# Attention averages of a two-layer graph kernel: the second group's halves of the partitions exchanged

## The diff under test

In `averages1` the graph b of group g now comes from partitions half b XOR g, and its average still goes to half b; before, source and destination were always the same half. The order of the products changes too: four neighbouring products now use the four combinations of source and destination half. To have the values and probabilities of group 1 in exchanged halves, ScalarE's copy of `h` for group 1 is made in two instructions, each of 64 partitions, from one half of the bank to the other half of `h`; VectorE takes group 1's values from that copy in SBUF and no longer from the bank. ScalarE's copy in later chunks also waits for VectorE to have read the buffer. The host orders the adjacency of the second layer to match.

```diff
                 if c >= 2:
                     act.wait_ge(s_ht, 2 * (c - 2) + g + 1)
+                    act.wait_ge(s_h_sb, 2 * (c - 2) + g + 1)
                 act.wait_ge(s_h, 2 * c + g + 1)
-                act.activation(h[c % 2][:, g, :], bank("h", c, g)[:, 0:D], ACT.Copy).then_inc(s_h_plain, 1)
+                if g == 0:
+                    act.activation(h[c % 2][:, g, :], bank("h", c, g)[:, 0:D], ACT.Copy).then_inc(s_h_plain, 2)
+                else:
+                    for b in range(2):
+                        act.activation(h[c % 2][half_of(1 - b), g, :], bank("h", c, g)[half_of(b), 0:D], ACT.Copy).then_inc(s_h_plain, 1)
...
-                dve.wait_ge(s_h_plain, 2 * c + g + 1)
-                dve.tensor_tensor(values[c][:, g, :, 0:DH1], bank("h", c, g)[:, 0:D].rearrange("p (a e) -> p a e", e=DH1),
+                dve.wait_ge(s_h_plain, 2 * (2 * c + g + 1))
+                plain = h[c % 2][:, g, :] if g == 1 else bank("h", c, g)[:, 0:D]
+                dve.tensor_tensor(values[c][:, g, :, 0:DH1], plain.rearrange("p (a e) -> p a e", e=DH1),
                                   b1_rep.rearrange("p (a e) -> p a e", e=DH1), ALU.add).then_inc(s_h_sb, 1)
...
-                pe.wait_ge(s_h_plain, 2 * c + g + 1)
+                pe.wait_ge(s_h_plain, 2 * (2 * c + g + 1))
                 flipped(bank("h_flip", c, g), lambda f: h[c % 2][:, g, piece(f)]).then_inc(s_ht, 1)
...
-                for cross in range(2):
-                    for head in range(H1):
-                        f, q = head // HEADS_PER_TILE, head % HEADS_PER_TILE
+                for head in range(H1):
+                    f, q = head // HEADS_PER_TILE, head % HEADS_PER_TILE
+                    for g in range(G):
                         for b in range(2):
-                            g = b ^ cross
-                            mm = pe.matmul(averages(c, g)[half_of(b), head, :], p1T[half_of(b), g, q // 2 * KT + f, q % 2, :],
-                                           values[c][half_of(b), g, head, :], start=True, stop=True)
+                            source = half_of(b ^ g)
+                            mm = pe.matmul(averages(c, g)[half_of(b), head, :], p1T[source, g, q // 2 * KT + f, q % 2, :],
+                                           values[c][source, g, head, :], start=True, stop=True)
                 mm.then_inc(s_pv1, 1)
...
+        in_place = edges.reshape(nodes, share // 4, 2, 2, nodes)
+        by_place = np.stack([in_place[:, :, 0], in_place[:, :, 1, ::-1]], axis=2).reshape(edges.shape)
```

More of the change, by code:

```diff
@@ L1448 @@
         shared = (columns, rows, gate_rows) + tuple(by_partition(w) for w in weights)
-        arrays = (first, x_rows, x_feat, by_head.reshape(2 * nodes, share * nodes), np.concatenate([edges, edges])) + shared
+        arrays = (first, x_rows, x_feat, by_head.reshape(2 * nodes, share * nodes), np.concatenate([by_place, by_place])) + shared
         in_maps.append({n: np.ascontiguousarray(a) for n, a in zip(INS, arrays)})
```

## What the kernel has to compute

```python
h = einsum('bnd,ade->bane', x, W)                    # 12 heads of 32
th = tanh(h)
attn = th @ w_src + swapaxes(th @ w_dst, 2, 3)       # 64 x 64 for each graph and head
attn = where(attn >= 0, attn, 0.2 * attn)
attn = softmax(where(adj, attn, -999.0), axis=-1)
feat_out = elu(einsum('banm,bame->bane', attn, h) + b)
gate = sigmoid(x @ H_w.T + H_b)
x = layernorm(x + gate * feat_out + (1 - gate) * x)
```

## Where the time went without the edit

| | us |
|---|---|
| time, median of 3 runs | 146.22 (146.06 to 146.39) |
| the profiled execution's own time | 145.98 |
| its span (slowest of 8 cores) | 144.1 |
| PE (TensorE matmul) busy | 127.9 (89%) |
| DVE (VectorE) busy | 103.0 (71%) |
| ACT (ScalarE) busy | 73.2 (51%) |
| POOL (GpSimd) busy | 61.5 (43%) |

### Profiler output for the unedited kernel

One profiled execution on the slowest core, in us unless ns is written; L12 is line 12 of the kernel. 1 busy time (PEld: TensorE's weight loads), 2 busy tenths in 40 slices (PEclk: granted clock), 3 DMA queues, 4 the chain that ended last, 5 costly groups with the idle time before them and its releaser, 6 DMA issues.

```text
span 144.1 us, 3768 instructions; the slowest of 8 cores (142.9 to 144.1 us)
## 1 busy us (share of the span) xinstructions
PE 127.9 (89%) x1504; PEld 120.7 (84%) x1504; DVE 103.0 (71%) x198; ACT 73.2 (51%) x156; POOL 61.5 (43%) x70
## 2 busy tenths in 40 slices
PE   5989799999999999998999999999899999997000
PEld 5979699999999989997799799998889998996000
DVE  0383824574326986759659898795999799998991
ACT  4366474714560455035433673973857289592500
POOL 8920045809992650169902034252004244424180
PEclk9999999999999999999999999999999999999555
DMA  3999999500000000000000000000001300002005
GB/s 90 248 296 249 314 354 330 223 2 0 5 0 0 7 5 0 5 0 0 13 19 0 5 14 14 5 0 0 18 14 27 116 0 2 5 0 114 0 0 218
DMA packets 4277, 9.75 MB, mean 68 GB/s; under 512 B 1106, under 2 KB 1940, under 8 KB 4260
## 3 DMA queue, kind: packets, MB, share of 16 engines
q1 hardware_dynamic: 4260, 9.51, 21.2%
HBM read 7.74 MB, written 1.77 MB: 66 GB/s over the span
## 4 chain that ended last, share of the span: by engine, by line
PE 66%; DVE 13%; DMA 8%; ACT 4%; issue 4%; SPq 2%; POOL 1%; POOLq 1%; ACTq 0%; DVEq 0%
PE bank L1106 14%; PE bank L1108 13%; PE bank L1107 13%; PE bank L1279 8%; PE bank L1123 8%; DMA cols<-columns 8%; DVE gate_bias L751 2%; PE bank L1204 2%; PE bank L1185 2%; PE bank L1256 2%; PE bank L1241 2%; DVE no_edge L845 1%; DVE x L831 1%; DVE stats L892 1%; ACT a L549 1%
## 5 line engine op out<-in xcount | busy, mean ns | idle before, releaser
L402 POOL TENSOR_TENSOR a<-a,max 128x768 f32<-128x768 f32 x8 | 12.4, 1556 | 18.7 <-DVE max L855 18.7
L374 POOL TENSOR_TENSOR s<-s,stat 128x768 f32<-128x768 f32 x4 | 5.9, 1474 | 17.7 <-DVE stat L801 17.7
L1279 PEld LDWEIGHTS bank<-h_and_values,p1T 64*64 64x64 f32 x384 | 11.5, 135 | 0.8 <-ACT p1T L559 0.4
L1279 PE MATMUL bank<-h_and_values,p1T 64*64 64x33 f32 x384 | 12.0, 220 | 0.0
L493 ACT ACTIVATE qT<-bank,cols 128x256 f32<-128x256 f32 x12 | 5.7, 476 | 11.7 <-PE bank L1108 11.1
L528 ACT ACTIVATE h_and_values<-bank 128x384 f32<-128x384 f32 x8 | 3.9, 490 | 11.7 <-PE bank L1108 11.7
L805 DVE TENSOR_REDUCE stat<-s 128x12 f32<-128x768 f32 x4 | 3.8, 953 | 7.6 <-ACT s L502 7.6
L1106 PE MATMUL bank<-xh,wq_hi 128*128 128x256 f32 x27 | 8.2, 303 | 1.0 <-DVE xl L764 1.0
L553 ACT ACTIVATE a<-a 128x768 f32<-128x768 f32 x8 | 6.8, 846 | 4.0 <-POOL a L402 4.0
L549 ACT ACTIVATE a<-bank 128x384 f32<-128x384 f32 x16 | 7.2, 500 | 3.2 <-PE bank L1256 3.2
L850 DVE COPY_PREDICATED_SCALAR a<-no_edge,masked_val 128x768 f32 x8 | 8.7, 1090 | 0.0
(11 more groups left out here) (146 smaller groups left out, 435.2 us busy)
## 6 DMA issues: line engine op xcount, KB each, us to landing
a<-first SPq DMA_DIRECT2D x3, 512.0 KB, 6.3
x_token<-x_tok SPq DMA_DIRECT2D x4, 384.0 KB, 15.8
x<-x_feat SPq DMA_DIRECT2D x3, 384.0 KB, 11.1
out<-z SPq DMA_DIRECT2D x3, 384.0 KB, 2.8
p1T<-wv SPq DMA_DIRECT2D x1, 576.0 KB, 9.7
h_and_values<-wf SPq DMA_DIRECT2D x1, 576.0 KB, 12.5
h_and_values<-w SPq DMA_DIRECT2D x1, 576.0 KB, 13.5
z<-hw_t SPq DMA_DIRECT2D x1, 576.0 KB, 16.7
```

The costliest lines, as they stand in the source:

```text
L374: pool.tensor_tensor(s0_blocks(c), s0_blocks(c), over_nodes(stat0[c % 2][:, 0, :], G * 2 * J0), ALU.subtract).then_inc(s_sub0, 1)
L402: pool.tensor_tensor(a1_blocks(c, part), a1_blocks(c, part), over_nodes(max1_blocks(c, part), OWN // 2), ALU.subtract).then_inc(s_sub1, 1)
L1279: mm = pe.matmul(averages(c, g)[half_of(b), head, :], p1T[half_of(b), g, q // 2 * KT + f, q % 2, :], values[c][half_of(b), g, head, :], st ...
```

## A guess before measuring

TensorE bounds up to about 99 us, then TensorE and VectorE are both nearly full and the end hangs on VectorE. Gains of 1.2 - 0.45 + 0.8 + 0.46 = 2.0 us gave 144.3 us, range 143.3 to 145.7.

## On the chip

The edit saved 1.3% of the run time.

| | before | after |
|---|---|---|
| time, median, us | 146.26 | 144.18 (143.64 to 145.27) |
| ratio to before | | 0.987 (95% interval 0.984 to 0.991) |
| profiled execution's own time, us | 145.98 | 145.27 |
| its span, slowest core, us | 144.1 | 143.5 (core 5) |
| median of its eight core spans, us | 143.65 | 141.5 |

The account below looks back on a forecast made before the run.

Parts of the forecast that it names:

- The size of a block: Averages blocks, 96 passes each: to fall from 2.99 to about 1.75 us, 1.2 us less, modelled on the first layer's scores.
- can gain only what it waits there: VectorE between the averages blocks: dense, so it gains only its waits of 1.77, 0.80 and 0.46 us.
- What the copies cost: Group 1's copy as two instructions, about 0.45 us each; last chunk's flip waits for it, so about 0.45 us given back.
- the addition to take its 0.54 us as before: VectorE's addition reading group 1 from SBUF: should take the same 0.54 us or so.
- 1.95 us early at the second block: Second gap: TensorE 1.95 us early, VectorE ready after its 0.80 us of slack, so another 0.8 us gained.
- the copies of the earlier chunks: ScalarE's split copies before the last chunk: lie beside other TensorE work and should cost little.
- 1.2 - 0.45 + 0.8 + 0.46 = 2.0 us: Whole gain: first gap, less the copy, plus second gap, plus the wait in front of the last block.
- The first term: First gap, where VectorE waited 1.77 us for the averages: gains 1.2 us from the shorter block.
- the second: Second term of the sum, at the last chunk's flip: about 0.45 us given back for group 1's split copy.

## Afterwards

### Why the prediction was right, and where its terms were off

**The main cause.** The gain of 2.1 us (146.26 to 144.18 us) comes from the order of the products over four source and destination quarters, which the exchanged halves of group 1 make possible: a chunk's 96 passes take 1.60 us in place of 2.99. With the new layout and the split copies kept, but the products put back into one group after the other, the block took 2.79 us and the kernel 146.36 us, as long as before (ratio 1.002, 0.999 to 1.004).

**The size of a block.** The prediction took the first layer's scores as the model, which already use four quarters, 48 passes in 0.93 us, and estimated 1.75 us. It was 1.60. Less the 0.22 us that one pass lasts, that is (1.60 - 0.22) / 96 = 14.4 ns for each pass; the scores have (0.93 - 0.22) / 48 = 14.8. So a row of the same kernel with the same quarters gave the pace, and taking the last pass's tail off first would have given 1.64 us. The Trainium skill, TensorEngine Tiling (Array Packing), Key Properties, says that different tiles can load weights and multiply in parallel; the trace agrees: 28.9 ns a pass over two quarters before, 14.4 over four.

**Four blocks save 5.6 us, the time falls by 2.1.** The prediction said that VectorE, nearly full from the first block on, can gain only what it waits there. That is what the traces show. Its waits for the averages were 1.77, 0.80 and 0.46 us and are now 0.40 us and none: 2.63 us won, of which it gave 0.47 us back in a new wait for the copies. The rest is idle time on TensorE, 1.84 us of it in front of the last block. With a third result buffer and only the first two blocks put back into one group after the other the kernel took 147.01 us, with only the last two put back 145.44 us on the same chip; were all blocks worth the same, the two times would be equal. Against the new order in all four, measured on another chip, the losses are about 2.1 and 0.6 us (ratios 0.997 and 0.987 against 0.983).

**What the copies cost: the right size by another path.** The prediction took 0.45 us for each half copy, as for the whole one, and took as much off the gain, because TensorE's flip of the last chunk already waited for that copy. The whole copy lasts 0.49 us in the trace of before; the half copies last 0.487 us each. TensorE's wait for the copy did grow, from 0.41 to 0.93 us, but this cost nothing that can be seen. The second block ended at 111.03 us and VectorE came to it only at 111.59, after a new wait of 0.47 us for the same copy, at its addition for group 1. Without that wait it would have come at about 111.12 us (an estimate from these rows), still behind the block. So the 0.47 us were lost on VectorE, by a wait that the prediction left out: it expected the addition to take its 0.54 us as before. By its own path the 0.45 us had no place as a term of the sum: it had TensorE 1.95 us early at the second block (1.2 + 1.2 - 0.45), which already holds them, and VectorE 1.2 + 0.8 = 2.0 us early, so the sum would have been 1.95 + 0.46 = 2.4 us. That the term stood in the sum all the same, and with the right size, was luck.

The Trainium skill, ScalarE: Activation LUTs, What ACT_TABLE_LOAD costs, gives for a 128-partition tile of N columns an activation with immediate scale and bias as 186 + 0.833 N ns. For N = 384 that would be 506 ns, an estimate by that page; the trace has 490 ns for 128 partitions and 487 for 64. In the chunk before, VectorE waited 0.67 us for the copy where it had waited 0.16, and its next wait for ScalarE shrank from 0.64 to 0.36 us. The first block began at 95.99 us against 96.15, no later than before, so the copies of the earlier chunks cost nothing that can be seen, as was forecast.

**The sum.** Predicted 1.2 - 0.45 + 0.8 + 0.46 = 2.0 us; measured on VectorE 1.37 - 0.47 + 0.80 + 0.46 = 2.16 us, beside 2.15 us between the median core spans (143.65 and 141.5). The first term was mis-sized by 0.17 us, from the block; the second was right for the wrong reason. Agreement to 0.01 us is chance: core 6 alone became 2.3 us shorter, part of which is that its first block began 0.16 us sooner. The time of the slowest core fell by 2.08 us.

**What it didn't foresee.** The last chunk's average reuses the buffer of chunk 1's result, and VectorE now reaches it sooner after that result goes out: before, 3.6 us lay between the end of the result (129.0 us) and the average (132.6 us); after, 3.1 us (127.1 and 130.2 us). Stores mostly land in 2.3 to 3.1 us, but one took 4.97 us and held a core for 1.98 us, and that execution took 145.27 us. A store as late would have held the kernel before too, for about 1.4 us (an estimate from these rows), so the smaller slack accounts for only some 0.5 us of it. With a third buffer the median stayed (143.73 against 143.78 us) and no core waited; that this narrows the spread is likely, not shown.

### What to carry to other kernels

When products are small enough for a quarter of TensorE's array, order them so that neighbours use all four pairs of source and destination halves, and take the new pace from a block of the same kernel that already does so. Count as gain only what the next engine waits for, block by block: here 5.6 us of shorter blocks were worth 2.1 us, most of it in the first two. When an instruction is split in two, look for every engine that waits for its end, and not only for the one that waited before. When a wait goes away, look at which buffer the next step reuses, since the slack in front of its store shrinks by as much.

### What the runs showed of the hardware

- Behind the idle time that a shorter block leaves, the granted clock can fall. With 1.8 us of idle time in front of it, the last block took 2.06, 2.35 and 2.59 us on three of the eight cores, and 1.60 on the others. The changed kernel run again showed 2.45 us on two cores, and with the third buffer it was 2.01 and 1.87 us on two. Why only some cores do this wasn't found. With only the first two blocks put back into the slower order 1.3 us of idle time stood there, and all eight cores had 1.60. The windows of core 1 of the kernel after (stretch, its length, PE busy, PEld, DVE, ACT, POOL, PEclk, DMA share, GB/s):

```profile
124.50:125.50 1.00, 0.40 (x4) 0.20 (x2) 1.00 (x3) 0.59 (x2) 0.83 (x2) 1.00 0.00 0
125.50:126.70 1.20, 0.00 (x0) 0.00 (x0) 1.20 (x4) 1.20 (x4) 0.00 (x0) 1.00 0.00 0
126.70:127.90 1.20, 1.20 (x62) 1.20 (x64) 1.20 (x4) 1.16 (x3) 0.00 (x0) 0.74 0.41 166
127.90:129.10 1.20, 1.16 (x44) 1.02 (x40) 1.20 (x4) 0.00 (x0) 0.09 (x1) 0.50 0.48 175
```

  On core 1 the granted clock falls from 1.00 (2.4 GHz) to 0.50 (1.2 GHz) within the block, after TensorE had nothing to do. It cost no time here, as VectorE was busy until 129.2 us or later; on the core with 2.59 us the block ended at 129.58 us and the division began at 129.63.
- Products that neighbour in time, come from different halves of the partitions and write the same PSUM bank showed no penalty: in the order of one group after the other 96 passes took 2.79 us, less than the 2.99 us of the order before, whose neighbours write two banks. The Trainium skill, TensorEngine Tiling (Array Packing), Gotcha 1: PSUM Pressure, says that different row tiles can't access the same bank simultaneously; if that cost anything here, the measured order was still the quicker one.
- A store of 384 KB lands in 2.3 to 3.1 us as a rule, but in 4.2 to 5.0 us on one to three of the eight cores in six of the eight profiled executions (not in those of the kernel before and of the changed kernel run again). What sets this apart wasn't found.
